# Cross attention's queries and the last attention's projections from fp32 to three fp16 products

## What was changed

The transposed rows of layers C and D are stored as two fp16 halves in the same bytes: ScalarE writes the high half, VectorE subtracts it from the bank and writes the low half. The weights `wq`, `wqp`, `dq`, `dk`, `dv` are halved once, in two new steps ("proj"): the high halves go to a new tile `whi`, the low halves over the float32 weights. Each float32 product becomes three fp16 products (high with high, high with low, low with high). The two steps are put into `ORDER` ahead of the other steps of digit 6; the rest of the order stays. The tile `zF` now shares memory with `outb`, so the last normalisation also waits for the store of the job before.

```diff
+ROUNDED = ("B", "C.xT", "C", "D.xT", "D")
+HALVES = ((0, 0), (0, 1), (1, 0))
...
-        return [("split", lane, n) for n in range(SPLITS)] + [("part", lane, n) for n in range(PARTED)]
+        return [("proj", lane, n) for n in range(2)] + [("split", lane, n) for n in range(SPLITS)] + [("part", lane, n) for n in range(PARTED)]
...
-    "0004110001404022141010011234234202466610610123066200130140642362401200134233110024102042103020100232"
+    "000411000140402214101001123423420246666610610123066200130140642362401200134233110024102042103020100232"
...
+        xparts = [t[:].bitcast(F16).rearrange("p (h w) -> p h w", h=2) for t in xnT]
+        whi = sb("whi", [128, 5 * D], F16)
...
-        zF = sb("zF", [128, SPS, D])
         outb = sb("outb", [128, SPS, D])
+        zF = outb
...
+        def proj_of(n):
+            names = (("wq", "wqp"), ("dq", "dk", "dv"))[n]
+            src = pk[:, PACK_AT[names[0]][0]:PACK_AT[names[-1]][1]]
+            return src, whi[:, 2 * n * D:(2 + 3 * n) * D], src.bitcast(F16)[:, 0:(2 + n) * D]
+
+        def wparts(part, a):
+            if part == 0:
+                return whi[:, a * D:(a + 1) * D]
+            n, b = (0, a) if a < 2 else (1, a - 2)
+            return proj_of(n)[2][:, b * D:(b + 1) * D]
...
                 elif h in ("C.q", "D.qk"):
-                    a, b = ("wq", "wqp") if h == "C.q" else ("dq", "dk")
-                    mm(o[:, 0:W], P(a), xnT[s][:], start=True, stop=True)
-                    last = mm(o[:, W:2 * W], P(b), xnT[s][:], start=True, stop=True)
+                    if g == 0:
+                        pe.wait_ge(s_wparts, 2 if h == "C.q" else 4)
+                    for n in range(2):
+                        a = n if h == "C.q" else 2 + n
+                        for k, (wh, xh) in enumerate(HALVES):
+                            last = mm(o[:, n * W:(n + 1) * W], wparts(wh, a), xparts[s][:, xh, :],
+                                      start=k == 0, stop=k == 2)
                 elif h == "D.v":
                     for i in range(SPS):
-                        last = mm(o[:, i * D:(i + 1) * D], xnT[s][:, i * T:(i + 1) * T], P("dv"),
-                                  start=True, stop=True)
+                        for k, (wh, xh) in enumerate(HALVES):
+                            last = mm(o[:, i * D:(i + 1) * D], xparts[s][:, xh, i * T:(i + 1) * T],
+                                      wparts(wh, 4), start=k == 0, stop=k == 2)
...
-                elif h in ("A.xT", "C.xT", "D.xT"):
+                elif h in ("C.xT", "D.xT"):
+                    act.activation(xparts[s][:, 0, :], o[:, 0:W], ACT.Copy).then_inc(s_hi[s], 1)
+                    return
+                elif h == "A.xT":
                     last = act.activation(xnT[s][:], o[:, 0:W], ACT.Copy)
...
+                elif kind == "proj":
+                    src, hi, lo = proj_of(st[2])
+                    act.wait_ge(s_const, N_CONST * 16)
+                    after(act, s_wparts, 2 * st[2])
+                    act.activation(hi, src, ACT.Copy).then_inc(s_wparts, 1)
...
                 elif kind == "moe_out":
                     act.wait_ge(s_rstdF, g + 1)
+                    after(act, s_store, 16 * g)
...
+                elif h in ("C.xT", "D.xT"):
+                    dve.wait_ge(s_hi[s], turn(ROUNDED, g, h))
+                    dve.tensor_tensor(xparts[s][:, 1, :], o[:, 0:W], xparts[s][:, 0, :], ALU.subtract
+                                      ).then_inc(s_read[s], 1)
...
+                elif kind == "proj":
+                    src, hi, lo = proj_of(st[2])
+                    dve.wait_ge(s_wparts, 2 * st[2] + 1)
+                    dve.tensor_tensor(lo, src, hi, ALU.subtract).then_inc(s_wparts, 1)
```

More of the change, by code:

```diff
@@ L299, in build @@
         s_w1hi, s_w1lo = sem("s_w1hi"), sem("s_w1lo")
+        s_wparts = sem("s_wparts")
         s_init_dve = sem("s_init_dve")
@@ L1060, in _ @@
                 elif kind == "lo":
-                    dve.wait_ge(s_hi[s], layer(g, st[2]))
+                    dve.wait_ge(s_hi[s], turn(ROUNDED, g, st[2]))
                     if st[2] == "C":
```

## What the kernel has to compute

```python
x = x + xattn0(_layernorm(x), ctx)            # A
x = x + moe_attention(_layernorm(x), ...)     # B
# C: _L1_xattn_ref(_layernorm(x), ctx)
q = _rope((x_query @ Wq.T).reshape(B, T_q, h, d).transpose(0, 2, 1, 3), T_q)
k = _rope((x_kv @ Wk.T)..., T_k);  v = (x_kv @ Wv.T)...
attn = softmax(einsum('bhqd,bhkd->bhqk', q, k) * SCALE)
x = x + einsum('bhqk,bhkd->bhqd', attn, v)... @ Wo.T
# D: _L1_ffn_ref(_layernorm(x))
q = einsum('btd,hdf->bhtf', x, Wq);  k = ... Wk;  v = ... Wv
wei = softmax(where(tril, einsum('bhtf,bhsf->bhts', q, k) * d ** -0.5, -inf))
y = x + layernorm(einsum('bhts,bhsf->bhtf', wei, v)...)
out = y + layernorm(moe(y))                   # two of eight experts, FF = 512
```

## Baseline

| | us |
|---|---|
| median of 3 runs (lowest, highest) | 480.44 (479.44, 483.3) |
| profiled execution, its own time | 480.46 |
| profiled execution, its span | 478.7 |
| TensorE (PE) busy | 444.1 (93%) |
| VectorE (DVE) busy | 347.1 (73%) |
| ScalarE (ACT) busy | 338.6 (71%) |
| GpSimd (POOL) busy | 264.2 (55%) |

### One profiled run, no edit

One profiled execution on the slowest core, in us unless ns is written; L12 is line 12 of the kernel. 1 busy time (PEld: TensorE's weight loads), 2 busy tenths in 40 slices (PEclk: granted clock), 3 DMA queues, 4 the chain that ended last, 5 costly groups with the idle time before them and its releaser, 6 DMA issues.

```text
span 478.7 us, 18876 instructions
## 1 busy us (share of the span) xinstructions
PE 444.1 (93%) x7733; PEld 369.8 (77%) x7733; DVE 347.1 (73%) x1041; ACT 338.6 (71%) x830; POOL 264.2 (55%) x512
## 2 busy tenths in 40 slices
PE   6879988988989999999999999999999999999893
PEld 4646565766666988788888888898898889889793
DVE  2688997887878688698975697757826948456563
ACT  2467777868967876976779868877687585665452
POOL 6794352141238586568474367484455766677302
PEclk9778998989999999999999999999999999999898
DMA  6930000000000000000000000000000000000000
GB/s 188 395 135 2 9 3 9 9 4 3 3 3 14 3 14 3 14 3 3 12 3 15 3 3 1 14 3 2 3 14 3 3 14 3 1 13 2 12 1 12
DMA packets 7948, 11.45 MB, mean 24 GB/s; under 512 B 600, under 2 KB 7224, under 8 KB 7480
## 3 DMA queue, kind: packets, MB, share of 16 engines
q1 hardware_dynamic: 7864, 10.24, 6.4%
HBM read 9.19 MB, written 1.05 MB: 21 GB/s over the span
## 4 chain that ended last, share of the span: by engine, by line
PE 69%; DVE 15%; POOL 4%; ACT 4%; issue 4%; SPq 1%; DMA 1%; POOLq 0%; DVEq 0%; ACTq 0%
PE bk L681 10%; PE bk L670 8%; PE bk L743 5%; PE bk L690 5%; PE bk L745 5%; PE bk L744 5%; DVE m L1083 4%; PE bk L656 4%; PE bk L694 3%; PE bk L649 3%; PE bk L626 2%; ACT w1f L863 2%; PE bk L530 2%; PE bk L590 2%; PE bk L576 2%
## 5 line engine op out<-in xcount | busy, mean ns | idle before, releaser
L884 ACT ACTIVATE hT<-bk,pk 128x256 f32<-128x256 f32 x256 | 107.2, 481 | 38.0 <-PE bk L745 37.2
L863 ACT ACTIVATE w1f<-bk 128x512 f32<-128x512 f32 (+1 forms) x192 | 98.7, 603 | 25.0 <-PE bk L656 24.4
L1203 POOL TENSOR_TENSOR w2f<-hT,w2f 128x256 f16<-128x256 f32 x112 | 75.6, 680 | 65.8 <-DVE w2f L1098 65.8
L1083 DVE TENSOR_REDUCE m<-bk 128x4 f16<-128x512 f32 (+1 forms) x192 | 105.5, 616 | 8.6 <-PE bk L656 8.3
L681 PE MATMUL bk<-w2f,hT 128*128 128x128 f32 x512 | 79.7, 278 | 0.0
L1098 DVE CAST w2f<-hT 128x256 f16<-128x256 f32 x128 | 45.9, 361 | 40.9 <-ACT hT L884 39.9
L743 PE MATMUL bk<-yhi,w1hi 128*128 128x256 f16 x256 | 70.6, 276 | 0.3 <-DVE acc L1014 0.2
L745 PE MATMUL bk<-yhi,w1lo 128*128 128x256 f16 x256 | 70.3, 274 | 0.0
L744 PE MATMUL bk<-ylo,w1hi 128*128 128x256 f16 x256 | 70.2, 274 | 0.0
L681 PEld LDWEIGHTS bk<-w2f,hT 128*128 128x128 f32 x512 | 67.6, 192 | 2.0 <-ACT hT L884 0.3
L670 PE MATMUL bk<-w1f,val 128*32 128x128 f32 (+1 forms) x1536 | 53.1, 281 | 1.2 <-ACT w1f L863 1.1
(11 more groups left out here) (162 smaller groups left out, 971.6 us busy)
## 6 DMA issues: line engine op xcount, KB each, us to landing
w1f<-in_w SPq DMA_DIRECT2D x1, 2048.0 KB, 14.1
w2f<-in_w SPq DMA_DIRECT2D x1, 2048.0 KB, 17.1
pk<-in_pack SPq DMA_DIRECT2D x1, 1690.0 KB, 7.6
xin<-in_x SPq DMA_DIRECT2D x8, 128.0 KB, 2.3
out<-outb SPq DMA_DIRECT2D x8, 128.0 KB, 1.8
ctxT<-in_turned SPq DMA_DIRECT2D x8, 77.0 KB
cin<-in_ctx SPq DMA_DIRECT2D x8, 77.0 KB
hf<-in_half SPq DMA_DIRECT2D x1, 416.0 KB, 9.7
```

The lines of the kernel that those rows point to most:

```text
L863: act.activation(probs[0:nk, ring(n, q), :], bank(g, st, q)[0:nk, :], ACT.Exp, scale=SCALE[L]).then_inc(s_exp, 1)
L884: act.activation(hT[:, k % HRING, :], bank(g, st)[:, m * W:(m + 1) * W], ACT.Relu, bias=P("b1")[:, k:k + 1]).then_inc(s_relu, 1)
L1083: dve.tensor_reduce(m8[s][:, i, NT * q:NT * (q + 1), 0], bank(g, st, q)[:, 0:NT * nk].rearrange("p (t k) -> p t k", t=NT), X_AXIS, ALU.max ...
L1203: pool.tensor_tensor(hlo(u), hT[:, k % HRING, :], hhi(u), ALU.subtract).then_inc(s_hlo, 1)
```

## On the chip

Run time went up by 4.3%.

The changed kernel takes 500.17 us, median of six runs (497.01 to 501.8), against 479.94 (477.12 to 483.3) for the kernel before: a ratio of 1.043, with a 95% interval from 1.039 to 1.047. It is slower by 20 us. The profiled execution took 499.65 us, with a span of 497.8.

The account below looks back on a forecast made before the run. TensorE was taken as the wall from 180 us, with lanes also waiting on each other earlier. The sum -4.4 + 3.2 + 0.5, about -0.7 us, gave 479.7 us, between 474.5 and 486; within 1% with 0.62.

Parts of the forecast that it names:

- The products give back up to 4.4 us: Projections on TensorE: three fp16 products take 0.33 us against 0.44 for one float32 product, saving 4.4 us if all counts.
- Each subtraction takes 0.35 us: VectorE, behind each of 16 transposes: one added subtraction of 256 columns takes about 0.35 us, 5.6 us in all.
- The projections lie for the most part ahead of 180 us, where the lanes wait on each other: Projections start from about 65 to 381 us, most in the mixed stretch; TensorE is the wall only from 180 us.
- TensorE waits 0.2 us more at each of the 16 transposes, 3.2 us in all: Between ScalarE's copy and the products: VectorE often isn't free at once, so TensorE waits 0.2 us more per hop, 3.2 us.
- The weights' halving costs 0.5 us at the start: At the start: halving the weights puts some 0.9 us on ScalarE and on VectorE, of which 0.5 is counted.
- The way to the other side, each subtraction late by 0.7 us, 487 us, with slower by over 1% at 0.23: At 16 hops VectorE takes subtractions late: 11.2 us waiting against 4.4, near 487 us; slower by over 1% with 0.23.

## Afterwards

### Why the prediction was wrong

The prediction was no change, 479.7 us; measured were 500.17, slower by 4.3%. The main cause is VectorE's subtraction of the high half behind each of the 16 transposes, by where it stands in VectorE's fixed order and by the PSUM bank that it holds, rather than by its work. With it taken out and everything else of the change kept the kernel took 476.9 us; with it alone added to the float32 kernel, 501.66.

- *The products give back up to 4.4 us.* The price of a product held. A float32 product over 256 columns took 0.44 us and an fp16 one 0.11, and three of these step by 0.11 in the changed kernel too. That three fp16 products are cheaper fits what the Trainium skill says in "FP8 and Floating Point Precision", TensorE Precision Notes: true float32 is four passes through the array; the trace agrees, 0.44 against 0.11. What the products gave in all was not measured alone. Without the subtraction the kernel was 3.1 us faster than before while it still carried the wait at the start, worth about 3 us; with the subtraction the fp16 kernel was 1.5 us faster than the float32 one and carried that wait too. That makes some 4.6 to 6 us, an estimate.
- *Each subtraction takes 0.35 us.* It took 0.415. As added work it costs almost nothing: 16 VectorE instructions of some 0.3 us, waiting for nothing and added to the kernel without the subtraction, brought it from 476.9 to 478.0 us.
- *The projections lie for the most part ahead of 180 us, where the lanes wait on each other.* This was misread: in the kernel before, only 8 of the 16 transposes were copied by 180 us, and the last projections began at 393 us and not at 381. Most of the loss fell there all the same: by the eighth copy the changed kernel was 13.0 us behind.
- *TensorE waits 0.2 us more at each of the 16 transposes, 3.2 us in all.* This is the step that failed. The subtraction costs 23.3 us (500.2 less 476.9), 1.5 each. The estimate looked only from the copy to the products, where one case left 0.41 us. On that path it was even too high: in the changed kernel the products waited directly for the subtraction in two of 16 cases, 0.58 us (they began 0.10 us after its end, though the list of waits names no releaser) and 1.31 us; in the rest they came 0.45 us or more after its end. Two other paths were left out.
  - *The bank.* Before, ScalarE's copy freed the transposes' bank; now VectorE's read does, often after work of other lanes. TensorE's next user of that bank then stood still: in one case the copy ended at 301.84, four maxima came first, the subtraction ran from 304.20, and the expert layer's product began at 304.66 after 1.14 us of idling. With the bank freed by the copy again, and the subtraction kept in its place but reading only the stored high half, the kernel took 489.85 us: 10.3 of the 23.3.
  - *VectorE's turn.* It stood still for 12.3 us in the changed kernel waiting for the copy, and the work of other lanes behind it came later. The Trainium skill says in "PSUM — Partial Sum Buffer", Engine vs sequencer instructions, that the queues of ScalarE, VectorE and GpSimd are strictly first in, first out. The runs agree: an instruction in these 16 places whose result nothing awaits took the kernel without the subtraction, 476.9 us, to 486.72 (482.14 to 487.47) when it waited for the copy and to 478.0 when it didn't. This is 4 to 9.5 us; the runs at a lower granted clock (0.957 and 0.950 against 0.973) were the longer ones. Between the traces of these two kernels TensorE's time without work rose by 5.5 us (from 37.0 to 42.5); its waits for VectorE's maxima make only 1.8 of that (from 3.6 to 5.4), and which of the delayed work cost the rest is not shown.
- *The weights' halving costs 0.5 us at the start.* It cost about 3, by runs that overlap a little. The work was as forecast (0.40 and 0.53 us on ScalarE), but one semaphore, counting high and low halves together, made ScalarE wait for VectorE between its two copies; VectorE's turn came 3.5 us later. With a semaphore of their own for the low halves the kernel took 497.1 us.
- *The way to the other side, each subtraction late by 0.7 us, 487 us, with slower by over 1% at 0.23.* The direction and the reason (a full VectorE in a fixed order) were right; the size, 11.2 us of waiting, was half of the 23.3 that came, as it priced the projections' own wait alone.

Part of the loss comes through TensorE's clock, as a consequence. In the profiled executions the mean granted clock was 0.971 without the subtraction and 0.947 with it; in the float32 kernel it was 0.967, and 0.950 with the subtraction alone added. Without the subtraction TensorE was busy for 437.4 of 474.3 us; in the changed kernel the same number of instructions kept it busy for 446.3 of 497.8. So of 23.5 us 14.6 are added idle time and 8.9 the same work taking longer, which is by estimate the clock's part. The float32 kernel, without and with the subtraction, gives 13.4 and 8.2.

One such stretch: in the changed kernel TensorE was busy for only 5.28 of the 7.70 us ahead of 147.7 us, with waits for VectorE's maxima among its idle time, and then ran for 10.2 us at a granted clock of 0.50, the lower level of 1.2 GHz. Stretches of the changed kernel: busy us of each engine with (x) instructions, then granted clock:

```profile
140.00:147.70 7.70, 5.28 (x170) 4.07 (x170) 6.57 (x15) 4.45 (x11) 4.55 (x9) 1.00 0.01 2
147.70:157.90 10.20, 9.21 (x119) 6.39 (x120) 4.69 (x13) 5.96 (x15) 2.27 (x6) 0.50 0.01 2
```

Over about these steps, between the same copies of two transposes, the changed kernel fell from 7.9 us behind (148.90 against 140.96) to 13.0 (170.48 against 157.46). How much of those 5 us is the clock and how much the waits was not separated by a run; TensorE's 9.21 busy us at half speed bound this stretch's part to 4.6.

### What to carry to other kernels

In a kernel whose engines go through one fixed order, price an added instruction by what stands behind it: whether its input is there when its turn comes, and what it then holds. An instruction that becomes the last reader of a bank moves the bank's release, and the next user of that bank pays, whatever it computes. Letting the early copy free the bank gave back 10.3 us here, but in a kernel whose low halves were zero: to keep them, the float32 rows must stand somewhere else than in the bank, which no run tried. Nor did a run move the subtraction to a place in VectorE's order where its input is already waiting. A semaphore of its own for each of two chained engines gave back about 3 us at the start.

### What was not expected of the hardware

The same fp16 products stepped by 0.21 us from 148.24 us on in the changed kernel, at a granted clock of 0.50, and by 0.11 us without the subtraction, at 1.00. A subtraction of two fp16 tiles in SBUF of 256 columns took VectorE 0.28 to 0.29 us (medians of three kernels), the one that read a float32 bank 0.415.
